# Turned halves split and joined behind the new state on VectorE, and ranks 5 to 7 turned by transfer

## The chip, the core and the metric

The kernel runs on one core of one Trainium2 chip. The core has TensorE (matmul), VectorE, ScalarE, GpSimd and SyncE, whose queue SP issues the DMAs. The profile calls them PE (PEld is its weight load), DVE, ACT, POOL and SP. The metric is the device time of one execution in microseconds, the median of several runs. All times below are microseconds unless marked ns.

## The reference

64 graphs of 128 nodes with 128 features go through five layers of a gated graph network with one set of GRU weights; the result is added to the input and normalised by row.

```python
A = (adj != 0).astype(x.dtype)
h = x
for l in range(weight.shape[0]):            # 5 layers
    m = jnp.einsum('bnd,de->bne', h, weight[l])
    agg = jnp.einsum('bij,bid->bjd', A, m)
    h = _gru_cell(agg, h, w_ih, w_hh, b_ih, b_hh)
...
# _gru_cell: r = sigmoid(i_r + h_r); z = sigmoid(i_z + h_z)
#            n = tanh(i_n + r * h_n); h = (1 - z) * n + z * h
x = _layernorm(x + h * mask[..., None], axis=-1)
```

## The kernel before

**Tiles and steps.** Four graphs make a tile of 128 x 512, features on partitions; there are 16 tiles and 80 steps, one layer of one tile each. `step_order` lays the steps out over five lanes, so that neighbouring steps belong to different tiles. Tiles 0 to 4 end in steps 20 to 24, the next six in 49 to 54, the last five in 75 to 79. The rank of a tile is its place in that order.

**One step.** States are held scaled, in two fp16 parts (`h_parts`), whose node-major form (`h_nodes`) comes by a DMA transpose that SP issues (`to_nodes`). TensorE makes, three passes each, `P_r`, `P_hn` and `P_z` from the old state, then `P_agg` of the next step, and adds the aggregate's part (`g_hi`, `g_lo`) to `P_r`, `P_in` and `P_z`. ScalarE does the r gate (L533), the z gate (L524), tanh (L538) and the casts `g_hi` (L545) and state high (L554). VectorE does, in the order of its loop at L916: `minus_change` of the step before (L670), `t_sb` (L685), `g_lo` of the next step (L696), the candidate (L691) and the new state of the step before (L677). GpSimd does `e_sb`, which is z times the old state (L993), and the state's low part (L1001).

**What sets the order.** Each engine runs its own program, written out by hand, and waits on semaphores. Tables keyed by step say what else a step holds: `ADJACENCY` (VectorE makes a tile's fp16 adjacency, L701), `START` (ScalarE scales a tile's start, L558), `PRODUCTS` (GpSimd, small columns), and the tables for finished tiles.

**Finished tiles.** A finished state is feature-major fp32 and must be turned to node-major. Ranks 0 to 4 (below `BY_TRANSFER`) go by a transfer: in the step of `SPLIT_UP` ScalarE copies the upper 16-bit halves (`split_up`, L577) and VectorE the lower ones (`split_down`, L752); SP transposes both by DMA in the next step (`turn_halves`, L343); two steps after the split GpSimd and VectorE join them (`join_up` L1024, `join_down` L758). Ranks 5 to 10 are turned by TensorE behind the step that `TURN` names (`turn`, L404); the last five likewise, near the end. Then ScalarE unscales (`unscale`, L591), GpSimd adds the input (`residual`, L1030), VectorE takes row statistics (`row_stats`, L776), two graphs at the step's start and two at its end. `norm_stage` computes the reciprocal deviations of a batch of ranks (`NORM_BATCHES`) in 12 small stages that `CHAIN` hands to steps, two a step; GpSimd normalises (L1036, `NORMALIZE` gives the columns per step) and SP stores.

Of the kernel before, what the change touches and what calls it, by code (L numbers as in the profile page):

```python
# [31 lines left out]
def gated_graph_layers(  # L32
# [51 lines left out]
    def done(step):  # L84
# [8 lines left out]
    PEAKS = {14: 4, 17: 5, 23: 6, 25: 7}  # L93
    EXPS = {14: 4, 17: 5, 23: 6, 25: 7}
    SIGMAS = {15: 4, 18: 5, 24: 6, 26: 7}
    PRODUCTS = {17: 4, 20: 5, 27: 6, 28: 7}
    START = {16: 5, 17: 6, 19: 7, 21: 8, 22: 9, 23: 10, 29: 11, 32: 12, 35: 13, 38: 14, 41: 15}
    ADJACENCY = {9: 5, 10: 6, 11: 7, 14: 8, 15: 9, 16: 10, 27: 11, 28: 12, 31: 13, 33: 14, 34: 15}
    FOLD = {6: 2, 8: 3, 10: 4}
    FOLD_HIGH = {0: 1, 7: 2, 9: 3, 11: 4}  # L100
# [6 lines left out]

    SPLIT_UP = {24: 0, 27: 1, 30: 2, 33: 3, 36: 4}  # L110
    BY_TRANSFER = 5
    TURN = {51: 5, 53: 6, 55: 7, 57: 8, 59: 9, 61: 10}
    TURN_EARLY = {77: 11, 78: 12, 79: 13}
    UNSCALE = {27: (0, (0, 1)), 28: (0, (2, 3)), 30: (1, (0, 1)), 31: (1, (2, 3)), 33: (2, (0, 1)), 34: (2, (2, 3)),
               36: (3, (0, 1)), 37: (3, (2, 3)), 39: (4, (0, 1)), 40: (4, (2, 3))}
    for _rank, _slot in ((5, 52), (6, 54), (7, 56), (8, 58), (9, 60), (10, 62)):
        UNSCALE[_slot] = (_rank, (0, 1, 2, 3))
    UNSCALE_LATE = {77: 11, 78: 12, 79: 13}
    RESIDUAL = {30: 0, 33: 1, 36: 2, 39: 3, 42: 4, 53: 5, 55: 6, 57: 7, 59: 8, 61: 9, 63: 10, 78: 11, 79: 12, 80: 13}
    STATS = {31: 0, 34: 1, 37: 2, 40: 3, 43: 4, 54: 5, 56: 6, 58: 7, 60: 8, 62: 9, 64: 10}  # L120

    NORM_BATCHES = [(0, 5), (5, 11), (11, 14), (14, 16)]
    NORM_BATCH_OF = [b for b, (r0, r1) in enumerate(NORM_BATCHES) for _ in range(r0, r1)]
    CHAIN = {44: (0, 0), 45: (0, 2), 46: (0, 4), 47: (0, 6), 48: (0, 8), 49: (0, 10),
             65: (1, 0), 66: (1, 2), 67: (1, 4), 68: (1, 6), 69: (1, 8), 70: (1, 10)}
    CHAIN_STAGES = 12

    ROOTED = len(NORM_BATCHES) - 2
    ROOTED_STAGES = 8
    NORMALIZE = {}  # L130
    _counts = {50: 3, 51: 3, 52: 3, 53: 1, 54: 3, 55: 1, 56: 3, 57: 1, 58: 2,
               72: 3, 73: 3, 74: 3, 75: 3, 76: 3, 77: 4, 78: 3, 79: 2}
    _next = 0
    for _slot, _count in _counts.items():
        NORMALIZE[_slot] = range(_next, _next + _count)
# [16 lines left out]
    with ctx:  # L152
# [365 lines left out]
        def _(act):  # L518
# [98 lines left out]
            for s in range(STEPS):  # L617
# [48 lines left out]
        def _(dve):  # L666
# [118 lines left out]
            def norm_stage(batch, i):  # L785
# [40 lines left out]
                                                         op0=ALU.mult, op1=ALU.mult)  # L826
                ins.then_inc(s_chain if i < CHAIN_STAGES - 1 else s_rstd, 1)

            def rooted_stage(batch, i):
                r0, r1 = NORM_BATCHES[batch]  # L830
                c = slice(r0 * PER_TILE, r1 * PER_TILE)
                if i < 3:
                    norm_stage(batch, i)
                    return
                if i == 4:
                    dve.wait_ge(s_root, batch - ROOTED + 1)
                else:
                    dve.wait_ge(s_chain, chained(batch) + i - (i > 4))
                if i == 3:
                    nc.vector.reciprocal(inverse[:, c], row_sum[:, c]).then_inc(s_inverse, 1)  # L840
                elif i == 4:
                    nc.vector.tensor_tensor(newton[:, c], rstd[:, c], rstd[:, c], ALU.mult).then_inc(s_chain, 1)
                elif i == 5:
                    nc.vector.scalar_tensor_tensor(out=half[:, c], in0=newton[:, c], scalar=-0.5 / C, in1=row_sum[:, c],
                                                   op0=ALU.mult, op1=ALU.mult).then_inc(s_chain, 1)
                elif i == 6:
                    nc.vector.scalar_tensor_tensor(out=rstd[:, c], in0=half[:, c], scalar=1.5, in1=rstd[:, c],
                                                   op0=ALU.add, op1=ALU.mult).then_inc(s_chain, 1)
                else:
                    nc.vector.scalar_tensor_tensor(out=shift[:, c], in0=mean_sum[:, c], scalar=-0.5, in1=rstd[:, c],  # L850
                                                   op0=ALU.mult, op1=ALU.mult).then_inc(s_rstd, 1)
# [64 lines left out]
            for s in range(END):  # L916
                if s == 1:
                    peaks_of(P_in[1], 3)
                    exponents(3)
                    sigmas(3)  # L920
                if 1 <= s < RAMP:
                    aggregate_low(s)
                if s >= 1:
                    minus_change(s - 1)
                if 1 <= s < LANES - 1:
                    adjacency(s + 1)
                if s in FOLD_LOW:
# [12 lines left out]
                if s in EXPS:  # L940
                    exponents(EXPS[s])
                if s in SIGMAS:
                    sigmas(SIGMAS[s])
                if s in CHAIN:
                    batch, first = CHAIN[s]
                    for i in (first, first + 1):
                        norm_stage(batch, i)
                if s in SPLIT_UP:
                    split_down(SPLIT_UP[s])
                if s - 2 in SPLIT_UP:  # L950
                    join_down(SPLIT_UP[s - 2])
# [34 lines left out]
        def _(pool):  # L986
# [64 lines left out]
            for s in range(END + 1):  # L1051
# [54 lines left out]
```

## Time and profile before

| | us |
|---|---|
| median of 3 runs | 387.11 (386.88 to 387.18) |
| profiled execution | 387.14 |
| its span | 385.3 |
| PE busy | 362.1 (94%) |
| DVE busy | 319.9 (83%) |
| ACT busy | 292.1 (76%) |
| POOL busy | 250.9 (65%) |

The span runs from the first to the last instruction; the profiled execution's own time holds 1.8 us more around it. Busy times are sums over a whole engine and don't tell which engine is waited for in a given stretch. Matmul lengths are modelled and overlap, so the distance from one matmul's start to that of the same matmul a step later is what tells a step's length. The chain that ended last is 76% PE and 9% DVE. TensorE's granted clock is 0.987 of full speed in the mean (2.4 GHz, the upper of its two levels, but for the ends).

### The profile page before, as it was taken

The page shows a single profiled execution, that of the slowest core. Times are in us where ns is not written, and L with a number is a line of the kernel's source. Part 1 is how long each engine was busy: PE and PEld are TensorE (multiplying, and loading weights), DVE is VectorE, ACT ScalarE, POOL GpSimd, SP SyncE. Part 2 cuts the span into 40 slices and gives each one's busy share as a digit, 9 for nine tenths or more (in the row PEclk, how much of TensorE's full clock was granted, in tenths as well). Part 3 has the DMA queues.
Part 4 walks back from the last instruction along what each step waited for, and adds up shares of the span by engine and source line. Part 5 has one row for each costly group of instructions (what it writes and reads, how often), then busy time and mean ns, then how long its engine had stood idle before and what let it go on. Part 6 is the DMA issues. An engine that isn't in the chain of part 4 may idle for free.

```text
span 385.3 us, 6865 instructions
## 1 busy us (share of the span) xinstructions
PE 362.1 (94%) x2159; PEld 185.2 (48%) x2159; DVE 319.9 (83%) x633; ACT 292.1 (76%) x499; POOL 250.9 (65%) x273
## 2 busy tenths in 40 slices
PE   1999999999999999999999999999999999999950
PEld 1544555555555554444455545555555555555520
DVE  7989888889898888988898878778877888777785
ACT  3677777868888788888897777888888677776773
POOL 1795655556575577667666555888866655588773
PEclk9999999999999999999999999999999999999995
DMA  8668655444555865676624332354342233324314
GB/s 242 145 103 182 124 120 120 86 110 111 130 127 127 139 136 117 149 141 122 132 55 79 60 55 56 69 122 84 83 83 56 54 61 75 61 54 111 90 46 137
DMA packets 123476, 40.00 MB, mean 104 GB/s; under 512 B 89904, under 2 KB 123312, under 8 KB 123440
## 3 DMA queue, kind: packets, MB, share of 16 engines
q1 hardware_dynamic: 122912, 39.31, 49.0%
q8 instruction: 17, 0.28, 0.3%
q10 hardware_dynamic: 528, 0.26, 0.2%
q14 instruction: 19, 0.16, 0.1%
HBM read 13.34 MB, written 4.19 MB: 46 GB/s over the span
## 4 chain that ended last, share of the span: by engine, by line
PE 76%; DVE 9%; issue 5%; ACT 3%; POOL 3%; DMA 1%; SPq 0%; DVEq 0%; ACTq 0%; POOLq 0%
PE P_r L373 8%; PE P_r L375 7%; PE P_r L374 7%; PE P_z L374 7%; PE P_z L375 7%; PE P_z L373 7%; PE P_agg L390 4%; PE P_agg L388 4%; PE P_hn L373 4%; PE P_in L373 4%; PE P_in L375 4%; PE P_in L374 4%; PE P_hn L374 4%; PE P_hn L375 4%; DVE t_sb L685 2%
## 5 line engine op out<-in xcount | busy, mean ns | idle before, releaser
L993 POOL TENSOR_TENSOR e_sb<-z_sb,hT 128x512 f32<-128x512 f32 x80 | 101.7, 1272 | 101.7 <-ACT z_sb L524 101.6
L1001 POOL TENSOR_TENSOR h_parts<-hT,h_parts 128x512 f16<-128x512 f32 x79 | 91.3, 1157 | 22.4 <-ACT h_parts L554 21.3
L524 ACT ACTIVATE z_sb<-P_z,bias_rz,scale 128x512 f32<-128x512 f32 x80 | 62.2, 778 | 53.5 <-PE P_z L375 53.2
L685 DVE SCALAR_TENSOR_TENSOR t_sb<-P_hn,scale,r_sb 128x512 f32<-128x512 f32 x80 | 60.0, 750 | 42.6 <-ACT r_sb L533 42.4
L538 ACT ACTIVATE P_in<-P_in,columns_sb,scale 128x512 f32<-128x512 f32 x80 | 59.8, 748 | 13.7 <-DVE P_in L691 13.2
L533 ACT ACTIVATE r_sb<-P_r,bias_rz,scale 128x512 f32<-128x512 f32 x80 | 62.3, 778 | 8.8 <-PE P_r L375 6.2
L670 DVE SCALAR_TENSOR_TENSOR P_in<-z_sb,P_in 128x512 f32<-128x512 f32 x80 | 55.4, 693 | 13.6 <-ACT P_in L538 13.3
L677 DVE SCALAR_TENSOR_TENSOR hT<-P_in,scale,e_sb 128x512 f32<-128x512 f32 x80 | 59.2, 741 | 0.3 <-POOL e_sb L993 0.3
L691 DVE TENSOR_TENSOR P_in<-P_in,t_sb 128x512 f32<-128x512 f32 x80 | 55.3, 691 | 0.4
L696 DVE TENSOR_TENSOR g_lo<-P_agg,g_hi 128x512 f16<-128x512 f32 x80 | 54.4, 680 | 0.0
L545 ACT CAST g_hi<-P_agg 128x512 f16<-128x512 f32 x80 | 46.3, 579 | 2.2 <-PE P_agg L390 2.2
L554 ACT CAST h_parts<-hT 128x512 f16<-128x512 f32 x76 | 46.3, 610 | 0.0
L390 PE MATMUL P_agg<-A,h_nodes 128*128 128x128 f16 x320 | 44.7, 220 | 0.0
L388 PE MATMUL P_agg<-A,h_nodes 128*128 128x128 f16 x320 | 44.7, 220 | 0.0
L390 PEld LDWEIGHTS P_agg<-A,h_nodes 128*128 128x128 f16 x320 | 31.5, 99 | 9.3
L388 PEld LDWEIGHTS P_agg<-A,h_nodes 128*128 128x128 f16 x320 | 31.5, 99 | 9.2
L373 PE MATMUL P_r<-g_hi,u_hi 128*128 128x512 f16 x80 | 30.4, 380 | 1.3 <-DVE g_lo L696 1.3
L373 PE MATMUL P_in<-g_hi,u_hi 128*128 128x512 f16 x80 | 30.3, 379 | 0.2 <-DVE hT L677 0.2
L373 PE MATMUL P_hn<-h_parts,whh_hi 128*128 128x512 f16 x80 | 30.4, 380 | 0.0
L373 PE MATMUL P_r<-h_parts,whh_hi 128*128 128x512 f16 x80 | 30.4, 380 | 0.0
L374 PE MATMUL P_hn<-h_parts,whh_hi 128*128 128x512 f16 x80 | 30.3, 379 | 0.0
L375 PE MATMUL P_hn<-h_parts,whh_lo 128*128 128x512 f16 x80 | 30.3, 379 | 0.0
(138 smaller groups left out, 708.0 us busy)
## 6 DMA issues: line engine op xcount, KB each, us to landing
adj_sb<-in_adj SPq DMA_DIRECT2D x16, 256.0 KB, 3.3
nodes<-in_x SPq DMA_DIRECT2D x16, 256.0 KB, 3.2
out_h<-nodes SPq DMA_DIRECT2D x15, 256.0 KB, 2.5
hT<-in_xT SPq DMA_DIRECT2D x12, 256.0 KB, 3.3
h_nodes<-h_parts SPq DMA_TRANSPOSE x79, 3.1
raw<-in_xT SPq DMA_DIRECT2D x4, 256.0 KB, 5.5
w_sb<-in_w_T SPq DMA_DIRECT2D x1, 384.0 KB, 3.5
wT_sb<-in_weightT SPq DMA_DIRECT2D x1, 320.0 KB, 5.0
```

The costliest lines, as they stand in the source:

```text
L373: nc.tensor.matmul(bank[:, :], w_hi, m_hi, start=first, stop=False)
L374: nc.tensor.matmul(bank[:, :], w_hi, m_lo, start=False, stop=False)
L375: return nc.tensor.matmul(bank[:, :], w_lo, m_hi, start=False, stop=last)
L388: nc.tensor.matmul(graph(P_agg[step % 2], q), graph(hi(h_nodes[b]), q), graph(A[t], q), start=True, stop=False)
L390: mm = nc.tensor.matmul(graph(P_agg[step % 2], q), graph(lo(h_nodes[b]), q), graph(A[t], q), start=False, stop=True)
L524: nc.scalar.activation(z_sb[step % 2][:, :], P_z[:, :], ACT.Sigmoid, bias=column(bias_rz, 1), scale=scale_col(step, OUT)).then_inc(s_zsig, 1)
L533: nc.scalar.activation(r_sb[step % 2][:, :], P_r[:, :], ACT.Sigmoid, bias=column(bias_rz, 0), scale=scale_col(step, OUT)).then_inc(s_rsig, 1)
L538: nc.scalar.activation(P_in[step % 2][:, :], P_in[step % 2][:, :], ACT.Tanh, bias=column(columns_sb, BIH + GN), scale=scale_col(step, OUT) ...
L677: nc.vector.scalar_tensor_tensor(out=hT[TILE[step]][:, :], in0=P_in[step % 2][:, :], scalar=scale_col(step, NEG), in1=e_sb[step % 2][:, :] ...
L685: nc.vector.scalar_tensor_tensor(out=t_sb[step % 2][:, :], in0=P_hn[:, :], scalar=scale_col(step, BHN), in1=r_sb[step % 2][:, :], op0=ALU. ...
L993: nc.gpsimd.tensor_tensor(e_sb[step % 2][:, :], z_sb[step % 2][:, :], hT[TILE[step]][:, :], ALU.mult).then_inc(s_e, 1)
L1001: nc.gpsimd.tensor_tensor(lo(h_parts[buf(step)]), hT[TILE[step]][:, :], hi(h_parts[buf(step)]), ALU.subtract).then_inc(s_hlo, 1)
```

## The change

On VectorE the calls of `split_down` and `join_down` stand behind the new state instead of in front of the candidate. `SPLIT_UP` gets ranks 5 to 7 (steps 51, 54, 57) and `BY_TRANSFER` is 8; `TURN` keeps ranks 8 to 10, in steps 62, 64 and 66. Ranks 0 to 4 are unscaled four and five steps after the split instead of three and four. The start scalings of tiles 11 to 15 and two sets of products move to steps 42 to 47. Ranks 5 to 10 are normalised in two batches of three; the second one's stages stand in up to three places of a step (`chain_part`). The normalisations per step in 71 to 79 change from 0, 3, 3, 3, 3, 3, 4, 3, 2 to 3, 3, 3, 3, 3, 3, 3, 2, 1.

```diff
@@ -93,8 +93,8 @@
     PEAKS = {14: 4, 17: 5, 23: 6, 25: 7}
     EXPS = {14: 4, 17: 5, 23: 6, 25: 7}
     SIGMAS = {15: 4, 18: 5, 24: 6, 26: 7}
-    PRODUCTS = {17: 4, 20: 5, 27: 6, 28: 7}
-    START = {16: 5, 17: 6, 19: 7, 21: 8, 22: 9, 23: 10, 29: 11, 32: 12, 35: 13, 38: 14, 41: 15}
+    PRODUCTS = {17: 4, 20: 5, 46: 6, 47: 7}
+    START = {16: 5, 17: 6, 19: 7, 21: 8, 22: 9, 23: 10, 42: 11, 43: 12, 44: 13, 45: 14, 46: 15}
     ADJACENCY = {9: 5, 10: 6, 11: 7, 14: 8, 15: 9, 16: 10, 27: 11, 28: 12, 31: 13, 33: 14, 34: 15}
     FOLD = {6: 2, 8: 3, 10: 4}
     FOLD_HIGH = {0: 1, 7: 2, 9: 3, 11: 4}
@@ -107,29 +107,33 @@
 
 
 
-    SPLIT_UP = {24: 0, 27: 1, 30: 2, 33: 3, 36: 4}
-    BY_TRANSFER = 5
-    TURN = {51: 5, 53: 6, 55: 7, 57: 8, 59: 9, 61: 10}
+    SPLIT_UP = {24: 0, 27: 1, 30: 2, 33: 3, 36: 4, 51: 5, 54: 6, 57: 7}
+    BY_TRANSFER = 8
+    TURN = {62: 8, 64: 9, 66: 10}
     TURN_EARLY = {77: 11, 78: 12, 79: 13}
-    UNSCALE = {27: (0, (0, 1)), 28: (0, (2, 3)), 30: (1, (0, 1)), 31: (1, (2, 3)), 33: (2, (0, 1)), 34: (2, (2, 3)),
-               36: (3, (0, 1)), 37: (3, (2, 3)), 39: (4, (0, 1)), 40: (4, (2, 3))}
-    for _rank, _slot in ((5, 52), (6, 54), (7, 56), (8, 58), (9, 60), (10, 62)):
-        UNSCALE[_slot] = (_rank, (0, 1, 2, 3))
+    UNSCALE = {63: (8, (0, 1, 2, 3)), 65: (9, (0, 1, 2, 3)), 67: (10, (0, 1, 2, 3))}
+    for _slot, _rank in SPLIT_UP.items():
+        UNSCALE[_slot + 4] = (_rank, (0, 1))
+        UNSCALE[_slot + 5] = (_rank, (2, 3))
     UNSCALE_LATE = {77: 11, 78: 12, 79: 13}
-    RESIDUAL = {30: 0, 33: 1, 36: 2, 39: 3, 42: 4, 53: 5, 55: 6, 57: 7, 59: 8, 61: 9, 63: 10, 78: 11, 79: 12, 80: 13}
-    STATS = {31: 0, 34: 1, 37: 2, 40: 3, 43: 4, 54: 5, 56: 6, 58: 7, 60: 8, 62: 9, 64: 10}
-
-    NORM_BATCHES = [(0, 5), (5, 11), (11, 14), (14, 16)]
+    RESIDUAL = {30: 0, 33: 1, 36: 2, 39: 3, 42: 4, 57: 5, 60: 6, 63: 7, 64: 8, 66: 9, 68: 10, 78: 11, 79: 12, 80: 13}
+    STATS = {31: 0, 34: 1, 37: 2, 40: 3, 43: 4, 58: 5, 61: 6, 64: 7, 65: 8, 67: 9, 69: 10}
+
+
+    NORM_BATCHES = [(0, 5), (5, 8), (8, 11), (11, 14), (14, 16)]
     NORM_BATCH_OF = [b for b, (r0, r1) in enumerate(NORM_BATCHES) for _ in range(r0, r1)]
-    CHAIN = {44: (0, 0), 45: (0, 2), 46: (0, 4), 47: (0, 6), 48: (0, 8), 49: (0, 10),
-             65: (1, 0), 66: (1, 2), 67: (1, 4), 68: (1, 6), 69: (1, 8), 70: (1, 10)}
+    CHAIN = {44: (0, (), (0, 1), ()), 45: (0, (), (2, 3), ()), 46: (0, (), (4, 5), ()), 47: (0, (), (6, 7), ()),
+             48: (0, (), (8, 9), ()), 49: (0, (), (10, 11), ()),
+             65: (1, (), (0, 1), ()), 66: (1, (), (2, 3), ()), 67: (1, (), (4, 5), ()), 68: (1, (), (6, 7), ()),
+             69: (1, (), (8, 9), ()), 70: (1, (), (10, 11), ()),
+             71: (2, (0,), (1,), (2,)), 72: (2, (3,), (4,), (5,)), 73: (2, (6,), (7,), (8,)), 74: (2, (9,), (10,), (11,))}
     CHAIN_STAGES = 12
 
     ROOTED = len(NORM_BATCHES) - 2
     ROOTED_STAGES = 8
     NORMALIZE = {}
     _counts = {50: 3, 51: 3, 52: 3, 53: 1, 54: 3, 55: 1, 56: 3, 57: 1, 58: 2,
-               72: 3, 73: 3, 74: 3, 75: 3, 76: 3, 77: 4, 78: 3, 79: 2}
+               71: 3, 72: 3, 73: 3, 74: 3, 75: 3, 76: 3, 77: 3, 78: 2, 79: 1}
     _next = 0
     for _slot, _count in _counts.items():
         NORMALIZE[_slot] = range(_next, _next + _count)
@@ -825,6 +829,10 @@
                     ins = nc.vector.scalar_tensor_tensor(out=shift[:, c], in0=mean_sum[:, c], scalar=-0.5, in1=rstd[:, c],
                                                          op0=ALU.mult, op1=ALU.mult)
                 ins.then_inc(s_chain if i < CHAIN_STAGES - 1 else s_rstd, 1)
+
+            def chain_part(entry, part):
+                for i in entry[part]:
+                    norm_stage(entry[0], i)
 
             def rooted_stage(batch, i):
                 r0, r1 = NORM_BATCHES[batch]
@@ -930,6 +938,8 @@
                     peaks_of(P_T, PEAKS[s])
                 if s in STATS:
                     row_stats(STATS[s], (0, 1))
+                if s in CHAIN:
+                    chain_part(CHAIN[s], 1)
                 reset_hidden(s)
                 if RAMP - 1 <= s < STEPS - 1:
                     aggregate_low(s + 1)
@@ -942,22 +952,22 @@
                 if s in SIGMAS:
                     sigmas(SIGMAS[s])
                 if s in CHAIN:
-                    batch, first = CHAIN[s]
-                    for i in (first, first + 1):
-                        norm_stage(batch, i)
+                    chain_part(CHAIN[s], 2)
+                candidate(s)
+                if s >= 1:
+                    new_state(s - 1)
                 if s in SPLIT_UP:
                     split_down(SPLIT_UP[s])
                 if s - 2 in SPLIT_UP:
                     join_down(SPLIT_UP[s - 2])
-                candidate(s)
-                if s >= 1:
-                    new_state(s - 1)
                 if s == END - 2:
                     row_stats(11, (0, 1, 2, 3))
                 if s in LARGEST:
                     largest(LARGEST[s])
                 if s in STATS:
                     row_stats(STATS[s], (2, 3))
+                if s in CHAIN:
+                    chain_part(CHAIN[s], 3)
             minus_change(END - 1)
             new_state(END - 1)
             row_stats(13, (0, 1, 2, 3))
```

VectorE, steps 30 and 31 before (L685 `t_sb`, L696 `g_lo`, L752 the split, L691 the candidate, L677 the new state, L670 `minus_change`, L776 row statistics):

```order
L685 SCALAR_TENSOR_TENSOR t_sb<-P_hn,scale,r_sb 128x512
L696 TENSOR_TENSOR g_lo<-P_agg,g_hi 128x512
L752 COPY split<-hT 128x512
L691 TENSOR_TENSOR P_in<-P_in,t_sb 128x512
L677 SCALAR_TENSOR_TENSOR hT<-P_in,scale,e_sb 128x512
L670 SCALAR_TENSOR_TENSOR P_in<-z_sb,P_in 128x512
L776 BN_STATS stats<-nodes 128x6 x2
L685 SCALAR_TENSOR_TENSOR t_sb<-P_hn,scale,r_sb 128x512
L696 TENSOR_TENSOR g_lo<-P_agg,g_hi 128x512
```

The same place now; the lines are those of the changed kernel (L689 `t_sb`, L756 the split, L681 the new state):

```order
L689 SCALAR_TENSOR_TENSOR t_sb<-P_hn,scale,r_sb 128x512
L700 TENSOR_TENSOR g_lo<-P_agg,g_hi 128x512
L695 TENSOR_TENSOR P_in<-P_in,t_sb 128x512
L681 SCALAR_TENSOR_TENSOR hT<-P_in,scale,e_sb 128x512
L756 COPY split<-hT 128x512
L674 SCALAR_TENSOR_TENSOR P_in<-z_sb,P_in 128x512
L780 BN_STATS stats<-nodes 128x6 x2
L689 SCALAR_TENSOR_TENSOR t_sb<-P_hn,scale,r_sb 128x512
L700 TENSOR_TENSOR g_lo<-P_agg,g_hi 128x512
```

The split has moved behind two instructions, from in front of the candidate to in front of `minus_change`.

TensorE at the end of step 51 before (`P_z`, the turn of rank 5 into `P_T`, the next step's `P_r`):

```order
L373 MATMUL P_z<-g_hi,u_hi 128x512
L374 MATMUL P_z<-g_lo,u_hi 128x512
L375 MATMUL P_z<-g_hi,u_lo 128x512
L404 MATMUL P_T<-ident,hT 128x128 x4
L373 MATMUL P_r<-h_parts,whh_hi 128x512
```

And now:

```order
L377 MATMUL P_z<-g_hi,u_hi 128x512
L378 MATMUL P_z<-g_lo,u_hi 128x512
L379 MATMUL P_z<-g_hi,u_lo 128x512
L377 MATMUL P_r<-h_parts,whh_hi 128x512
L378 MATMUL P_r<-h_parts,whh_hi 128x512
```

The four fp32 transposes are gone here; the next step's `P_r` follows `P_z`.

GpSimd, steps 78 to 80 before (`e_sb` L993, the residual L1030, normalisations L1036):

```order
L993 TENSOR_TENSOR e_sb<-z_sb,hT 128x512
L1030 TENSOR_TENSOR nodes<-plain,nodes 128x512
L1036 TENSOR_SCALAR nodes<-nodes,rstd,shift 128x128 x3
L993 TENSOR_TENSOR e_sb<-z_sb,hT 128x512
L1030 TENSOR_TENSOR nodes<-plain,nodes 128x512
L1036 TENSOR_SCALAR nodes<-nodes,rstd,shift 128x128 x2
L1030 TENSOR_TENSOR nodes<-plain,nodes 128x512
L993 TENSOR_TENSOR e_sb<-z_sb,hT 128x512
L1030 TENSOR_TENSOR nodes<-plain,nodes 128x512
```

And now (L1003, L1040, L1046):

```order
L1003 TENSOR_TENSOR e_sb<-z_sb,hT 128x512
L1040 TENSOR_TENSOR nodes<-plain,nodes 128x512
L1046 TENSOR_SCALAR nodes<-nodes,rstd,shift 128x128 x2
L1003 TENSOR_TENSOR e_sb<-z_sb,hT 128x512
L1040 TENSOR_TENSOR nodes<-plain,nodes 128x512
L1046 TENSOR_SCALAR nodes<-nodes,rstd,shift 128x128
L1040 TENSOR_TENSOR nodes<-plain,nodes 128x512
L1003 TENSOR_TENSOR e_sb<-z_sb,hT 128x512
L1040 TENSOR_TENSOR nodes<-plain,nodes 128x512
```

Steps 78 and 79 hold one normalisation less each, in front of the last `e_sb`.

## Rows read from the trace of the kernel before

**Rows 1.** Timeline, TensorE: start and length in us, engine, line, operation, out<-in, shapes.

```profile
104.97 0.38 PE L375 MATMUL P_r<-h_parts,whh_lo 128*128 128x512 f16 x1
...
109.30 0.38 PE L375 MATMUL P_r<-h_parts,whh_lo 128*128 128x512 f16 x1
...
152.89 0.38 PE L375 MATMUL P_r<-h_parts,whh_lo 128*128 128x512 f16 x1
...
189.19 0.38 PE L375 MATMUL P_r<-h_parts,whh_lo 128*128 128x512 f16 x1
...
241.17 0.38 PE L375 MATMUL P_r<-h_parts,whh_lo 128*128 128x512 f16 x1
...
245.93 0.38 PE L375 MATMUL P_r<-h_parts,whh_lo 128*128 128x512 f16 x1
```

**Rows 2.** Waits, 126 to 200 us: who for whom, us in total, times, longest.

```profile
PEld P_hn L373 <- DVE t_sb L685: 3.6, 10, 0.5
...
PEld P_r L373 <- DVE g_lo L696: 2.1, 8, 0.3
```

**Rows 3.** Waits of the whole span, ScalarE's z gate.

```profile
ACT z_sb L524 <- PE P_z L375: 53.2, 62, 1.2
```

**Rows 4.** Timeline, a free step (20 to 21), all engines.

```profile
104.82 0.78 ACT L524 ACTIVATE z_sb<-P_z,bias_rz,scale 128x512 f32<-128x512 f32 x1 [0.46 <-PE P_z L375]
...
105.67 1.27 POOL L993 TENSOR_TENSOR e_sb<-z_sb,hT 128x512 f32<-128x512 f32 x1 [1.86 <-ACT z_sb L524]
...
106.90 1.16 POOL L1001 TENSOR_TENSOR h_parts<-hT,h_parts 128x512 f16<-128x512 f32 x1
...
107.58 0.75 DVE L685 SCALAR_TENSOR_TENSOR t_sb<-P_hn,scale,r_sb 128x512 f32<-128x512 f32 x1 [0.40 <-ACT r_sb L533]
...
108.84 0.69 DVE L691 TENSOR_TENSOR P_in<-P_in,t_sb 128x512 f32<-128x512 f32 x1
...
109.51 0.38 PE L373 MATMUL P_hn<-h_parts,whh_hi 128*128 128x512 f16 x1
```

**Rows 5.** Timeline, late steps (32 to 35), VectorE and TensorE.

```profile
161.31 0.75 DVE L685 SCALAR_TENSOR_TENSOR t_sb<-P_hn,scale,r_sb 128x512 f32<-128x512 f32 x1 [0.48 <-ACT r_sb L533]
...
162.57 0.45 DVE L758 COPY plain<-halves 128x512 uint16<-128x512 uint16 x1
...
162.91 0.70 DVE L691 TENSOR_TENSOR P_in<-P_in,t_sb 128x512 f32<-128x512 f32 x1
...
164.44 0.69 DVE L670 SCALAR_TENSOR_TENSOR P_in<-z_sb,P_in 128x512 f32<-128x512 f32 x1 [0.17 <-ACT P_in L538]
...
165.74 0.75 DVE L685 SCALAR_TENSOR_TENSOR t_sb<-P_hn,scale,r_sb 128x512 f32<-128x512 f32 x1 [0.60 <-ACT r_sb L533]
...
170.05 0.48 DVE L776 BATCH_NORM_STATS2 stats<-nodes 128x6 f32<-128x128 f32 x2
...
170.74 0.75 DVE L685 SCALAR_TENSOR_TENSOR t_sb<-P_hn,scale,r_sb 128x512 f32<-128x512 f32 x1 [0.22 <-ACT r_sb L533]
...
171.55 0.39 PE L373 MATMUL P_hn<-h_parts,whh_hi 128*128 128x512 f16 x1
```

**Rows 6.** Timeline, step 4, GpSimd and VectorE.

```profile
30.60 1.15 POOL L1001 TENSOR_TENSOR h_parts<-hT,h_parts 128x512 f16<-128x512 f32 x1
30.65 1.38 DVE L701 TENSOR_SCALAR A<-adj_sb 128x512 f16<-128x512 f32 x1
```

**Rows 7.** Timeline, last steps, GpSimd, ScalarE and VectorE.

```profile
369.15 0.88 POOL L1036 TENSOR_SCALAR nodes<-nodes,rstd,shift 128x128 f32<-128x128 f32 x2
...
370.13 0.78 ACT L524 ACTIVATE z_sb<-P_z,bias_rz,scale 128x512 f32<-128x512 f32 x1 [0.65 <-PE P_z L375]
...
371.22 1.27 POOL L993 TENSOR_TENSOR e_sb<-z_sb,hT 128x512 f32<-128x512 f32 x1
...
372.58 0.75 DVE L677 SCALAR_TENSOR_TENSOR hT<-P_in,scale,e_sb 128x512 f32<-128x512 f32 x1 [0.30 <-POOL e_sb L993]
```

**Rows 8.** DMA issues: operation, count, KB each, median us to landing.

```profile
halves<-split SPq DMA_TRANSPOSE x5, 3.6
```

## The prediction

> **What bounds the kernel now.** I read the times of one recurring matmul first, to have the length of every step. The last matmul that adds the old state into `P_r` comes every 4.33 us in a step where nothing waits (104.97 to 109.30) [rows 1]; within it TensorE has no gap, so TensorE sets the pace, 80 steps of it. Two stretches are longer. Steps 31 to 38 take 189.19 - 152.89 = 36.30 us, where 8 x 4.33 = 34.64: 1.66 us are lost [rows 1]. And a step that ends in a turn on TensorE takes 245.93 - 241.17 = 4.76, so a turn costs 0.43; there are six of them (steps 51, 53, ... 61) [rows 1].
>
> Then I read the waits of the first stretch, to see who holds TensorE there. Weight loads of `P_hn` wait for VectorE's `t_sb` ten times, those of `P_r` for its `g_lo` eight times [rows 2]. So VectorE is late there. The timeline of a late step shows why. From `t_sb` to the next `t_sb` it takes 165.74 - 161.31 = 4.43, more than TensorE's 4.33 [rows 5]. The ring is `t_sb`, `g_lo`, the copy of the turned halves, candidate, tanh, state cast, r gate, `t_sb`. The copy starts at 162.57 and the candidate 0.34 later: without it the ring is 4.09, and loses nothing. Every copy and every adjacency instruction in front of the candidate puts 0.34 into it, and lateness adds up until it reaches TensorE.
>
> How much lateness TensorE bears: in a free step `P_hn` starts 109.51 - 107.58 = 1.93 after `t_sb` [rows 4]; where it waits, 171.55 - 170.74 = 0.81 [rows 5]. The slack is 1.12 us.
>
> **The change part by part.**
>
> *Three turns leave TensorE* (ranks 5, 6, 7): 3 x 0.43 = 1.29 us. TensorE binds there, nothing covers it, so all of it comes off, if what takes their place stays off the path.
>
> *Ten copies move from in front of the candidate to behind the new state; six are new there* (steps 51 to 59). The ring then holds at most an adjacency instruction: 4.09 + 0.34 = 4.43 in steps 27, 28, 31, 33 and 34, and 4.09 in the others, which gives back 0.24 a step. What the copy delays now is `minus_change`, and by it the next `t_sb`. In the late step it would stand between the new state and 164.44: candidate 162.91, two instructions of 0.63 (1.26 for two from 107.58 to 108.84 [rows 4]) bring 164.17, the copy's 0.34 bring 164.51. So 0.07 if the copy runs at once.
>
> It won't always run at once. A VectorE instruction of this fast kind, 0.45 long alone [rows 5], took 1.38 us where GpSimd was at work: it started at 30.65, GpSimd's subtraction ran from 30.60 to 31.75, and it ended at 32.03, 0.28 behind that [rows 6]. The hole between `g_lo` and candidate is one in which GpSimd mostly waits; behind the new state it is busy. In a free step `e_sb` runs from 105.67 to 106.94 and `h_parts` from 106.90 to 108.06 [rows 4]. A copy that waits for `e_sb` ends at 107.22; the next instruction starts 0.11 before a copy's end (163.02 against 162.91 [rows 5]), so `minus_change` is at 107.11 and `t_sb` 0.63 later at 107.74, 0.16 behind 107.58. With two row statistics between (0.48 [rows 5]; after the splits of steps 30, 33, 36 and 57) it is 0.64 late. If it waits for `h_parts` too, it is 108.06 + 0.17 + 0.63 = 108.86: 1.28 late, 1.76 with statistics. The ends are thus 0 and 1.28 (1.76). I take 0.16 (0.64): the row shows a wait for one running instruction.
>
> The Trainium skill (SBUF — State Buffer, Who interferes with whom) says that VectorE's two-port copies and GpSimd exclude each other for one whole instruction, and the second to issue blocks fully. Only a lock that is free between two GpSimd instructions lets the copy in before `h_parts`; by that rule the cost is the 0.16 that I take, not 1.28. The row of 1.38 agrees as to the blocking; of two operations without a gap it says nothing.
>
> This lateness isn't a sum over copies, since `e_sb` follows the z gate, and so TensorE: each copy sets `t_sb` to at most 0.16 or 0.64 behind its free place. The ring can add 0.10 in an adjacency step (0.34 - 0.24). From 0.64 in step 31: 0.74, then 0.50, 0.60, 0.64 again with step 33's statistics, 0.74. That is below 1.12, so TensorE never waits and the 1.66 us come back. In steps 51 to 59 the ring has no insert at all and the peak is 0.64.
>
> *The halves' transfer* starts when the later split is done, now 107.22 - 104.82 = 2.40 behind the z gate. It lands 3.6 later [rows 8], at 6.0; GpSimd's joining copy stands behind `h_parts` of the step after next, 108.06 - 104.82 + 4.33 = 7.57. It has 1.6 to spare. The SP queue holds the next state transfer behind it for about a microsecond; that is used a good two steps later.
>
> *Edits costed at nothing.* Five start scalings go from steps 29 to 41 to steps 42 to 46, the unscalings one step later, so that ScalarE never has two extras in a step; ScalarE waits 53.2 us for TensorE in front of 62 z gates, 0.86 each [rows 3], which covers one extra of about 0.7. Without cover the z gate would be late by that and have to overrun the slack of about a microsecond. Three joining copies and the small products on GpSimd lie in front of `e_sb`, which the new state needs only behind the next candidate, 108.84 - 106.94 = 1.9 later [rows 4]. The second norm batch becomes two of 12 columns, twelve more tiny VectorE steps in steps 71 to 74, where VectorE has no copies.
>
> *Tail.* The last new state waited 0.30 for `e_sb` [rows 7]. One of the two normalisations before it in step 79 goes (0.88 / 2 = 0.44). `e_sb` starts 0.85 behind the z gate at the earliest (104.82 to 105.67), 370.13 + 0.85 = 370.98 instead of 371.22. I take 0.24; the ends are 0 and 0.30.
>
> Sum: 1.66 + 1.29 + 0.24 = 3.19. The profiled execution took 387.14 (span 385.3 and 1.8 around it; 0.03 over the median of the runs): 387.14 - 3.19 = 383.95, so 383.9.
>
> **The rivals.**
>
> *The copies wait out both GpSimd operations where VectorE is not late.* For it: the two stand without a gap in a free step (106.94, 106.90). Against it: where VectorE is late there is a gap, since the state cast comes late too. It would hit seven copies, those of steps 24, 51, 53, 54, 56, 57 and 59: six by 1.28 - 1.12 = 0.16 and one by 1.76 - 1.12 = 0.64, 1.60 together: 385.5.
>
> *The stall stays.* If the amount of VectorE's work decides and not its place, the 1.66 stays and the turns and the tail alone count: 387.14 - 1.53 = 385.6. For it: the copies stay on VectorE. Against it: idle time of 0.17 and 0.60 in the late step [rows 5].
>
> *Slower.* All 16 copies wait out both operations and TensorE pays each time: 12 x 0.16 + 4 x 0.64 = 4.48, so 388.4. It decides when the copies' waits reach 3.19 us in sum, 0.2 a copy. Against it stands the gap of the late steps, in which ten of the copies lie.
>
> *The change doesn't do what it says for ranks 5 to 7*: a halves' transfer later than 1.6 us blocks GpSimd's joining copy, and TensorE waits for what is behind it: about 387.
>
> **How the numbers follow.** Forecast 0.64, copies behind both operations 0.16, stall stays 0.08, late transfer 0.05, slower 0.07. What a measurement here can tell from no change is 0.2%, 0.8 us. Faster: the first three, less a little, 0.86; same 0.07; slower 0.07. The low end is 383.5, the tail's full 0.30 and a few tenths of steps I counted as free; the high end of 386.0 takes in the two rivals at 385.5 and 385.6.
>
> **What would show it.** Right: `P_r` rows 4.33 apart in steps 31 to 62, with 4.76 only behind the turns of steps 62, 64 and 66; copies behind the new state of 0.4 to 1.3 us that end 0.28 behind an `e_sb`; `t_sb` with no weight load waiting for it. Wrong: copies of over 2 us, weight loads of `P_hn` waiting for `t_sb` in steps 51 to 60, or GpSimd waiting for a transfer in front of a joining copy.

## The result and the profile after

| | before | after |
|---|---|---|
| median of the runs (range) | 387.11 (386.13 to 387.34) | 384.51 (383.68 to 384.99) |
| profiled execution, span | 387.14, 385.3 | 384.50, 382.7 |

Seven runs each; the ratio is 0.9938, 95% interval 0.9926 to 0.995. The change makes the kernel faster by 2.6 us (1.9 to 2.9 by the interval), 0.6 less than forecast. Among all runs below, one of the kernel before (439.4) and one of the kernel with the ScalarE edits undone (2186.88) are far slower than the rest; the ratios leave them out, and the two medians that hold them would be 0.1 lower at most without them.

The step lengths come first, as in [rows 1]: the same matmul of the profile after, at the starts of steps 31, 39, 51, 62, 73 and 76 (start and length in us, engine, line, operation, output<-inputs, shapes).

```profile
152.77 0.38 PE L379 MATMUL P_r<-h_parts,whh_lo 128*128 128x512 f16 x1
...
187.42 0.38 PE L379 MATMUL P_r<-h_parts,whh_lo 128*128 128x512 f16 x1
...
239.40 0.38 PE L379 MATMUL P_r<-h_parts,whh_lo 128*128 128x512 f16 x1
...
287.05 0.38 PE L379 MATMUL P_r<-h_parts,whh_lo 128*128 128x512 f16 x1
...
336.01 0.38 PE L379 MATMUL P_r<-h_parts,whh_lo 128*128 128x512 f16 x1
...
349.42 0.38 PE L379 MATMUL P_r<-h_parts,whh_lo 128*128 128x512 f16 x1
```

| steps, `P_r` to `P_r` | before | after | difference | forecast |
|---|---|---|---|---|
| 31 to 39, the stall | 36.30 | 34.65 | -1.65 | -1.66 |
| 51 to 62, the turns of ranks 5 to 7 | 50.26 | 47.65 | -2.61 | |
| 62 to 67, the turns of ranks 8 to 10 | 21.66 | 22.97 | +1.31 | -1.29 with the row above |
| 73 to 76, the new batch's stages | 13.00 | 13.41 | +0.41 | 0 |
| 79 to the end of the span | 19.4 | 19.4 | 0 | -0.24 |
| 23 to 79, all | 247.83 | 245.30 | -2.53 | -2.95 |

Before step 23 the two executions differ by 0.13 (its `P_r` stands at 118.13 before and at 118.00 after); later kernels scatter there from 117.15 to 118.42. Nearly all of this scatter lies in front of the first step, whose `P_r` comes between 13.00 and 14.29 in the ten profiles. So kernels are compared below from step 23 to step 79 where tenths matter. Steps 31 to 38 have the free length of 8 x 4.33, and the six turns' 4.76 is left behind steps 62, 64 and 66 alone.

The waits of the profile after, 120 to 200 us (who for whom: us in total, times, longest), are the answer to [rows 2]. The view has no row of a weight load that waits for `t_sb` or `g_lo` (nor has that of 235 to 290 us, with the six new copies), and TensorE is the engine waited for again: 15 z gates wait for it here, where 4 did before.

```profile
ACT z_sb L528 <- PE P_z L379: 8.8, 15, 1.2
```

The timeline after of step 30, with the split of rank 2 at its new place, on VectorE and GpSimd:

```profile
153.09 0.74 DVE L681 SCALAR_TENSOR_TENSOR hT<-P_in,scale,e_sb 128x512 f32<-128x512 f32 x1
...
153.47 1.27 POOL L1003 TENSOR_TENSOR e_sb<-z_sb,hT 128x512 f32<-128x512 f32 x1 [0.53 <-ACT z_sb L528]
153.75 1.27 DVE L756 COPY split<-hT 128x512 uint16<-128x512 uint16 x1
...
154.70 1.34 POOL L1011 TENSOR_TENSOR h_parts<-hT,h_parts 128x512 f16<-128x512 f32 x1
154.94 0.68 DVE L674 SCALAR_TENSOR_TENSOR P_in<-z_sb,P_in 128x512 f32<-128x512 f32 x1
...
155.94 0.72 DVE L689 SCALAR_TENSOR_TENSOR t_sb<-P_hn,scale,r_sb 128x512 f32<-128x512 f32 x1
```

`e_sb` ends at 153.47 + 1.27 = 154.74, the split at 155.02, 0.28 behind it. GpSimd's `h_parts` stands ready and follows without a gap, yet the copy gets in between the two; `h_parts` lasts 1.34 instead of 1.16 [rows 4]. All 16 copies end 0.28 to 0.33 behind an `e_sb`. In nine of them `h_parts` stands ready like this and lasts 1.34 or 1.36, among them all seven that the first rival names; in the other seven it comes later or is held for 0.1 at most. `t_sb` starts 155.94 - 152.77 = 3.17 behind its `P_r` row here, with two row statistics in between, where it is 2.61 in a free step (104.97 to 107.58 [rows 1, 4]). Behind a copy without statistics it is 2.78 to 2.81 in steps 51 to 60, and 3.39 at most anywhere between steps 23 and 62. The lengths of the copies after (count: shortest, median and longest in ns, first and last start in us):

```profile
L756 DVE COPY split<-hT x8: 501/1250/1282, 127.7 to 270.7; 128x512 uint16<-128x512 uint16 x8
...
L762 DVE COPY plain<-halves x8: 754/1140/1525, 136.7 to 279.5; 128x512 uint16<-128x512 uint16 x8
```

What was lost is in steps 73 to 75. The timeline after, of the second batch's stages that stand behind `minus_change`:

```profile
329.63 1.16 POOL L1011 TENSOR_TENSOR h_parts<-hT,h_parts 128x512 f16<-128x512 f32 x1 [0.31 <-ACT h_parts L558]
329.66 1.17 DVE L796 SCALAR_TENSOR_TENSOR square_sum<-stats 128x12 f32<-128x12 f32 x1
...
334.35 1.16 POOL L1011 TENSOR_TENSOR h_parts<-hT,h_parts 128x512 f16<-128x512 f32 x1 [0.69 <-ACT h_parts L558]
334.37 1.16 DVE L810 TENSOR_SCALAR rstd<-row_sum 128x12 int32<-128x12 int32 x1
...
335.45 0.74 DVE L689 SCALAR_TENSOR_TENSOR t_sb<-P_hn,scale,r_sb 128x512 f32<-128x512 f32 x1
...
339.97 0.74 DVE L689 SCALAR_TENSOR_TENSOR t_sb<-P_hn,scale,r_sb 128x512 f32<-128x512 f32 x1
```

A stage of 12 columns takes 0.17 or less elsewhere in the same batch and 1.16 here: it starts 0.02 or 0.03 behind the start of `h_parts`, ends with it, and `t_sb` stands behind it. In step 73 `t_sb` starts 339.97 - 336.01 = 3.96 behind its `P_r` row. In steps 71 to 74 it is 0.98, 1.17, 1.35 and 1.52 later than in a free step; from the second on that is more than the slack of 1.12, and the steps behind those take 4.36, 4.52 and 4.53. TensorE's weight loads wait for `t_sb` and `g_lo` just there, in the waits after, 325 to 350 us:

```profile
PEld P_hn L377 <- DVE t_sb L689: 1.5, 4, 0.5
...
PEld P_r L377 <- DVE g_lo L700: 0.8, 3, 0.3
```

In the tail the last new state does come without a wait, 2.90 sooner than in [rows 7] where the last `P_r` (365.96 before, 363.30 after) is 2.66 sooner, so the 0.24 were there. Then they go. After, VectorE and GpSimd (L681 the new state, L1040 the residual of rank 14, L796 the first stage of the norm of ranks 11 to 13):

```profile
369.68 0.75 DVE L681 SCALAR_TENSOR_TENSOR hT<-P_in,scale,e_sb 128x512 f32<-128x512 f32 x1
...
370.71 1.26 POOL L1040 TENSOR_TENSOR nodes<-plain,nodes 128x512 f32<-128x512 f32 x1 [1.11 <-ACT plain L595]
371.25 0.76 DVE L796 SCALAR_TENSOR_TENSOR square_sum<-stats 128x12 f32<-128x12 f32 x1
...
378.12 0.17 DVE L858 SCALAR_TENSOR_TENSOR shift<-mean_sum,rstd 128x8 f32<-128x8 f32 x1
```

And the same before:

```profile
373.37 1.26 POOL L1030 TENSOR_TENSOR nodes<-plain,nodes 128x512 f32<-128x512 f32 x1 [0.88 <-ACT plain L591]
...
374.14 0.52 DVE L792 SCALAR_TENSOR_TENSOR square_sum<-stats 128x12 f32<-128x12 f32 x1
...
380.78 0.17 DVE L850 SCALAR_TENSOR_TENSOR shift<-mean_sum,rstd 128x8 f32<-128x8 f32 x1
```

The residual starts 7.41 behind the last `P_r` in both, and L796 (L792 before; 0.76, before 0.52) ends with it; the last `shift` starts 14.82 behind that `P_r` both times. Coming sooner only made the wait longer.

### The profile page after: what moved, and what is told of

It reads as the page before. It is cut to its first block, busy times and chain, and to the rows that moved or that the text cites. A ratio compares the mean times of both kernels' runs of the same rounds, so it can differ in the third digit from the quotient of the medians.

```text
span 382.7 us, 6888 instructions
## 1 busy us (share of the span) xinstructions
PE 359.8 (94%) x2147; PEld 184.2 (48%) x2147; DVE 335.1 (88%) x653; ACT 295.3 (77%) x502; POOL 255.5 (67%) x276
## 4 chain that ended last, share of the span: by engine, by line
PE 87%; DVE 8%; ACT 2%; issue 1%; DMA 1%; DVEq 0%; SPq 0%; ACTq 0%
PE P_r L377 9%; PE P_r L379 9%; PE P_r L378 9%; PE P_z L379 9%; PE P_z L378 9%; PE P_z L377 9%; PE P_agg L394 4%; PE P_agg L392 4%; PE P_hn L377 4%; PE P_in L378 4%; PE P_in L377 4%; PE P_in L379 4%; PE P_hn L379 4%; PE P_hn L378 4%; DMA w_sb<-in_w_T 1%
## 5 line engine op out<-in xcount | busy, mean ns | idle before, releaser
L1003 POOL TENSOR_TENSOR e_sb<-z_sb,hT 128x512 f32<-128x512 f32 x80 | 101.9, 1273 | 95.6 <-ACT z_sb L528 95.4
L1011 POOL TENSOR_TENSOR h_parts<-hT,h_parts 128x512 f16<-128x512 f32 x79 | 93.3, 1181 | 21.1 <-ACT h_parts L558 19.9
L689 DVE SCALAR_TENSOR_TENSOR t_sb<-P_hn,scale,r_sb 128x512 f32<-128x512 f32 x80 | 59.8, 748 | 29.9 <-ACT r_sb L537 29.5
L674 DVE SCALAR_TENSOR_TENSOR P_in<-z_sb,P_in 128x512 f32<-128x512 f32 x80 | 55.3, 691 | 8.9 <-ACT P_in L542 8.3
L681 DVE SCALAR_TENSOR_TENSOR hT<-P_in,scale,e_sb 128x512 f32<-128x512 f32 x80 | 59.3, 741 | 0.1
L695 DVE TENSOR_TENSOR P_in<-P_in,t_sb 128x512 f32<-128x512 f32 x80 | 55.2, 690 | 0.4
L377 PE MATMUL P_r<-h_parts,whh_hi 128*128 128x512 f16 x80 | 30.3, 379 | 0.0
L378 PE MATMUL P_r<-h_parts,whh_hi 128*128 128x512 f16 x80 | 30.3, 379 | 0.0
L379 PE MATMUL P_r<-h_parts,whh_lo 128*128 128x512 f16 x80 | 30.3, 379 | 0.0
```

Source lines behind the costliest of these rows:

```text
L377: nc.tensor.matmul(bank[:, :], w_hi, m_hi, start=first, stop=False)
L378: nc.tensor.matmul(bank[:, :], w_hi, m_lo, start=False, stop=False)
L379: return nc.tensor.matmul(bank[:, :], w_lo, m_hi, start=False, stop=last)
L681: nc.vector.scalar_tensor_tensor(out=hT[TILE[step]][:, :], in0=P_in[step % 2][:, :], scalar=scale_col(step, NEG), in1=e_sb[step % 2][:, :] ...
L689: nc.vector.scalar_tensor_tensor(out=t_sb[step % 2][:, :], in0=P_hn[:, :], scalar=scale_col(step, BHN), in1=r_sb[step % 2][:, :], op0=ALU. ...
L1003: nc.gpsimd.tensor_tensor(e_sb[step % 2][:, :], z_sb[step % 2][:, :], hT[TILE[step]][:, :], ALU.mult).then_inc(s_e, 1)
```

## The experiments

Theory: the place of the copies gave the 1.66, because behind the new state they wait for one GpSimd operation and TensorE doesn't notice; the missing 0.6 is the second batch's stages behind `h_parts` (0.42) and the tail's residual (0.24). Rivals: that something else of the change gave the 1.66 or took the 0.42, that a copy's wait costs TensorE part of its length, and that the ScalarE edits cost. The kernel before ran beside the experiments: 386.66 in the median beside "The move alone", "The rest without the move", "The ScalarE edits undone" and "All stages in the hole", 386.57 beside the other four.

**The move alone.** The kernel before, with only this:

```diff
+                candidate(s)
+                if s >= 1:
+                    new_state(s - 1)
                 if s in SPLIT_UP:
...
                     join_down(SPLIT_UP[s - 2])
-                candidate(s)
-                if s >= 1:
-                    new_state(s - 1)
```

> The kernel before with the one edit that the copies stand behind the new state; same ranks by transfer, same tables. My theory: the place alone takes the 1.66 us out of steps 31 to 38, 385.45; the copies end 0.28 us behind e_sb. Rival (ScalarE's start scalings and unscalings in the same steps, which the change also moved, are the cause): the stall stays, 387.1.

Measured 385.27, ratio 0.9959 (0.9944 to 0.9973). Steps 31 to 38 in its timeline:

```profile
152.28 0.38 PE L375 MATMUL P_r<-h_parts,whh_lo 128*128 128x512 f16 x1
...
186.93 0.38 PE L375 MATMUL P_r<-h_parts,whh_lo 128*128 128x512 f16 x1
```

34.65, as after, with all six turns still there (50.27 from step 51 to 62). The move alone gives the 1.66 (36.30 - 34.65 = 1.65).

**The rest without the move.** The kernel after, with the copies in front of the candidate again (the same diff, turned round).

> The changed kernel with the copies in front of the candidate again, all 16 of them. My theory: most of the stall of steps 31 to 38 returns, 1.2 to 1.7 us, 385.7 to 386.2; in steps 51 to 59, where no adjacency instruction stands in front of the candidate, nothing is lost and the three turns stay saved. Rival (ScalarE's extras): 384.5, no stall.

Measured 386.91, ratio 1.0004 (0.9994 to 1.0015): a miss, higher than the range. Steps 51 to 61 lose nothing (47.65), but the stall is 2.70 and not 1.66. Step 34 alone takes 6.03, where it is 4.96 in the kernel before. Its timeline (L1040 a residual, L705 adjacency, L756 the split, L695 the candidate):

```profile
166.41 1.27 POOL L1040 TENSOR_TENSOR nodes<-plain,nodes 128x512 f32<-128x512 f32 x1
...
167.28 0.69 DVE L705 TENSOR_SCALAR A<-adj_sb 128x512 f16<-128x512 f32 x1
167.65 1.44 POOL L1003 TENSOR_TENSOR e_sb<-z_sb,hT 128x512 f32<-128x512 f32 x1
...
167.89 1.49 DVE L756 COPY split<-hT 128x512 uint16<-128x512 uint16 x1
169.30 0.69 DVE L695 TENSOR_TENSOR P_in<-P_in,t_sb 128x512 f32<-128x512 f32 x1
```

The split comes 0.24 behind the start of `e_sb`, waits it out, and the candidate with it: 169.30, 1.41 behind the copy's start where it is 0.34 in [rows 5]. The same place in the kernel before (L591 an unscaling, L701 adjacency, L752 the split, L993 `e_sb`):

```profile
166.50 0.70 ACT L591 ACTIVATE plain<-plain,scale 128x128 f32<-128x128 f32 x2
...
167.00 0.68 DVE L701 TENSOR_SCALAR A<-adj_sb 128x512 f16<-128x512 f32 x1
...
167.60 0.41 DVE L752 COPY split<-hT 128x512 uint16<-128x512 uint16 x1
...
167.94 1.27 POOL L993 TENSOR_TENSOR e_sb<-z_sb,hT 128x512 f32<-128x512 f32 x1 [0.55 <-ACT z_sb L524]
```

There the adjacency waits for a residual just as long, but ScalarE unscales in front of the z gate, and so `e_sb` starts 0.34 behind the split. The change has moved that unscaling; `e_sb` follows the residual at once, in front of the split. In front of the candidate a copy is cheap only while it meets GpSimd idle, and a shift of a few tenths of a microsecond decides that.

**The ScalarE edits undone.** The kernel after, with the starts, products and unscalings of ranks 0 to 4 where they were:

```diff
-    START = {16: 5, ..., 42: 11, 43: 12, 44: 13, 45: 14, 46: 15}
+    START = {16: 5, ..., 29: 11, 32: 12, 35: 13, 38: 14, 41: 15}
...
-        UNSCALE[_slot + 4] = (_rank, (0, 1))
+        UNSCALE[_slot + (3 if _rank < 5 else 4)] = (_rank, (0, 1))
```

> The changed kernel with the start scalings, the products and the unscalings of ranks 0 to 4 in the steps in which they were before. My theory: ScalarE waits for TensorE in front of the z gate long enough, so nothing changes, 384.5, steps 31 to 38 at 4.33 us. Rival (two ScalarE extras in a step make the z gate and what follows late): some or all of the 1.66 us return, up to 386.2.

Measured 384.56, ratio 0.9935 (0.9919 to 0.9951); 245.29 from step 23 to 79, where the kernel after has 245.30. With the copies behind the new state these edits neither cost nor give anything; with the copies in the old place the moved unscaling is what lengthens step 34 above, as its rows read.

**Copies that don't wait.** The kernel after, each copy written as a maximum over one element:

```diff
-                nc.vector.tensor_copy(lo(split[rank % 2]), lower_halves(hT[RANKED[rank]])).then_inc(s_split_down, 1)
+                nc.vector.tensor_reduce(lo(split[rank % 2]), lower_halves(hT[RANKED[rank]]).rearrange("p (c k) -> p c k", k=1), AX.X,
+                                        ALU.max).then_inc(s_split_down, 1)
```

> The changed kernel with VectorE's 16 copies written as a maximum over one element, which does not use the fast form. My theory (the fast copies exclude GpSimd, and wait for e_sb): these take a constant 0.7 us or so, start while e_sb runs and don't end 0.28 behind it, and GpSimd's h_parts behind them take 1.16 again instead of 1.34; the time stays 384.5, because the lateness of the copies never reached TensorE. Rival (the waits behind e_sb cost time): some tenths below 384.5.

Measured 383.93, ratio 0.9934 (0.9921 to 0.9947); 245.31 from step 23 to 79. The split of step 30 in its timeline (L1005 is `e_sb`):

```profile
152.62 1.27 POOL L1005 TENSOR_TENSOR e_sb<-z_sb,hT 128x512 f32<-128x512 f32 x1 [0.71 <-ACT z_sb L528]
152.79 0.68 DVE L756 TENSOR_REDUCE split<-hT 128x512 uint16<-128x512 uint16 x1
...
153.38 0.69 DVE L674 SCALAR_TENSOR_TENSOR P_in<-z_sb,P_in 128x512 f32<-128x512 f32 x1
```

It runs for 0.68 inside `e_sb` and `minus_change` follows 0.59 behind its start, where after it was 1.19. All `h_parts` behind these copies last 1.15 to 1.17 again. The median is 0.58 below the kernel after, as the rival has it, but that lies in front of the first step: its `P_r` comes at 13.00 in the profile here and at 13.85 in that of the kernel after, and from step 23 on nothing is gained. The waits behind `e_sb` cost the kernel after nothing.

**Two copies for one.** The kernel after, each copy preceded by one into a spare buffer that nothing reads:

```diff
+                nc.vector.tensor_copy(spare[rank][:, :], lower_halves(hT[RANKED[rank]]))
                 nc.vector.tensor_copy(lo(split[rank % 2]), lower_halves(hT[RANKED[rank]])).then_inc(s_split_down, 1)
```

> The changed kernel with every one of the 16 copies preceded by a second one of the same size into a spare buffer that nothing reads: the price of a later minus_change. If both copies run in one go behind e_sb, minus_change is 0.34 later than now, 0.50 (0.98 with statistics) behind its free place, still under the slack of 1.12, and the time stays 384.5. If GpSimd's h_parts gets in between the two, minus_change is more than 1.28 (1.76) late and TensorE waits 0.3 to 0.8 us for each: several us more, 388 or above.

Measured 387.63, ratio 1.0031 (1.0017 to 1.0045), 3.42 more than after from step 23 to 79. The pair of step 51 (L757, L758; L1006 `e_sb`, L1014 `h_parts`):

```profile
246.38 1.27 POOL L1006 TENSOR_TENSOR e_sb<-z_sb,hT 128x512 f32<-128x512 f32 x1 [0.49 <-ACT z_sb L529]
246.67 1.25 DVE L757 COPY spare<-hT 128x512 uint16<-128x512 uint16 x1
...
247.60 1.33 POOL L1014 TENSOR_TENSOR h_parts<-hT,h_parts 128x512 f16<-128x512 f32 x1
247.85 1.38 DVE L758 COPY split<-hT 128x512 uint16<-128x512 uint16 x1
```

The first copy comes in behind `e_sb`, `h_parts` behind that copy, and the second copy waits `h_parts` out: the engines alternate. Three of the 16 pairs go so, at 126.93, 246.67 and 268.71, all where VectorE is not late; the others run on together. Here TensorE pays: steps 26 to 30 take 5.17, 5.26, 4.51, 4.44 and 4.44, steps 35 and 36 4.43 and 4.76, steps 53 and 58 4.67 and 4.73. Behind the second and third of these pairs `t_sb` starts 4.09 and 4.14 behind its `P_r` row, 0.36 and 0.41 beyond a free step's 2.61 and the slack of 1.12, and the next step is longer by 0.34 and 0.40. So neither number of the expectation came, since few pairs straddle `h_parts`, but the slack is real, and one copy is within it.

**All stages in the hole.** The kernel after, the second batch's three stages of a step in front of the candidate:

```diff
-             71: (2, (0,), (1,), (2,)), 72: (2, (3,), (4,), (5,)), ...
+             71: (2, (), (0, 1, 2), ()), 72: (2, (), (3, 4, 5), ()), ...
```

> The changed kernel with the second norm batch's stages all in front of the candidate, three a step in steps 71 to 74. My theory: the stages that stand right behind minus_change wait for GpSimd's h_parts (1.16 us instead of 0.16), and that costs the 0.42 us of steps 73 to 75; in front of the candidate GpSimd is idle, so these steps are 4.33 us again and the time is about 0.4 below the changed kernel's, 384.1. Rival (twelve more VectorE instructions are too much in these steps, wherever they stand): steps of 4.5 us remain, 384.5.

Measured 388.75, ratio 1.0047 (1.003 to 1.0064): a miss by 4.6, and slower than before. Steps 72 to 75 take 5.19, 5.74, 5.74 and 5.75. In its timeline (L806 a stage, L695 the candidate):

```profile
331.79 1.26 POOL L1003 TENSOR_TENSOR e_sb<-z_sb,hT 128x512 f32<-128x512 f32 x1 [0.25 <-ACT z_sb L528]
331.80 1.28 DVE L806 SCALAR_TENSOR_TENSOR row_sum<-gap_square,square_sum 128x12 f32<-128x12 f32 x1
...
333.00 0.69 DVE L695 TENSOR_TENSOR P_in<-P_in,t_sb 128x512 f32<-128x512 f32 x1
```

The third stage starts 0.01 behind `e_sb` and holds the candidate for its whole length. The expectation took GpSimd to be idle there, as it mostly is earlier; three stages reach into the next `e_sb`.

**One in the hole, two behind the new state.**

```diff
-             71: (2, (0,), (1,), (2,)), 72: (2, (3,), (4,), (5,)), ...
+             71: (2, (), (0,), (1, 2)), 72: (2, (), (3,), (4, 5)), ...
```

> The changed kernel with the second batch's stages as one in front of the candidate and two behind the new state, none behind minus_change. My theory after the run with three in front of the candidate: a stage loses where it meets a GpSimd operation, and costs where it does so in front of the candidate or right in front of t_sb. Behind the new state the wait for e_sb is borne as the copies' is; steps 73 to 75 come back to 4.33 us, 384.1. Rival: the second of the two stages waits for h_parts, and steps of 4.5 us remain, 384.5.

Measured 383.94, ratio 0.9933 (0.9922 to 0.9944); 244.87 from step 23 to 79, 0.43 less than after, and steps 73 to 75 take 4.33 each. Its timeline (L1003 `e_sb`, L825 and L829 stages, L674 `minus_change`):

```profile
340.32 1.27 POOL L1003 TENSOR_TENSOR e_sb<-z_sb,hT 128x512 f32<-128x512 f32 x1 [0.28 <-ACT z_sb L528]
...
340.90 0.72 DVE L825 SCALAR_TENSOR_TENSOR rstd<-newton,rstd 128x12 f32<-128x12 f32 x1
...
341.74 0.69 DVE L674 SCALAR_TENSOR_TENSOR P_in<-z_sb,P_in 128x512 f32<-128x512 f32 x1
...
345.99 1.08 DVE L829 SCALAR_TENSOR_TENSOR shift<-mean_sum,rstd 128x12 f32<-128x12 f32 x1
```

The first stage still waits, 0.72 long until `e_sb` is done, but now in front of `minus_change`, where lateness is borne. Once, in step 75, the second stage waits `h_parts` out as the rival has it (1.08); `t_sb` is then 1.04 later than in a free step, under the slack, and the step stays at 4.33. The same stages cost 0.42 in one place and nothing in the other: this settles the 0.42.

**The tail's order, on top of that.** Three of the four folds of rank 15 in front of the first stage of the last batch but one, so that this comes behind the residual:

```diff
-            for b in range(PER_TILE):
-                rooted_stage(early, b)
-                finish(15, (b,))
-            row_stats(14, (0, 1))
+            finish(15, (0, 1, 2))
+            rooted_stage(early, 0)
+            finish(15, (3,))
+            rooted_stage(early, 1)
+            row_stats(14, (0,))
...
```

> The run before this one, and in the tail the first three parts of rank 15's last addition (L769) and two of rank 14's statistics stand in front of and between the first norm stages, so that VectorE doesn't wait for rank 14's residual on GpSimd in square_sum (0.76 us). My theory: the end comes 0.3 to 0.6 us sooner after the last step's P_r than 19.4, and the time is 383.6. Rival (the chain of stages itself is the bound in the tail, not VectorE's wait): 19.4 remains, 384.1.

Measured 383.21, ratio 0.9919 (0.9904 to 0.9934), the lowest median here. In its timeline (L796 the first stage, L659 normalisations):

```profile
369.48 1.26 POOL L1044 TENSOR_TENSOR nodes<-plain,nodes 128x512 f32<-128x512 f32 x1 [1.11 <-ACT plain L595]
...
371.06 0.17 DVE L796 SCALAR_TENSOR_TENSOR square_sum<-stats 128x12 f32<-128x12 f32 x1
...
373.66 2.42 ACT L659 ACTIVATE nodes<-nodes,shift,rstd 128x128 f32<-128x128 f32 x6 [1.06 <-DVE shift L858]
...
376.81 0.17 DVE L858 SCALAR_TENSOR_TENSOR shift<-mean_sum,rstd 128x8 f32<-128x8 f32 x1
```

The stage takes 0.17 instead of 0.76, but the last `shift` is 14.73 behind the last `P_r` (362.08), against 14.83 in the kernel above: 0.1 is gained, not the 0.3 to 0.6 of the expectation. The stage also stands behind three folds now, and starts 8.98 behind that `P_r`, where in the kernel after it started 7.95 behind and ended 8.71 behind its own. So the run doesn't show that the residual alone held the 0.24. What is late next, as the rows read, is ScalarE's second root, whose input is ready at 375.13 while six normalisations hold ScalarE until 376.08; in the kernel after it is the same (376.44 and 377.39). No kernel tried another order of these. The rest of the 0.7 between the medians of the last two kernels is within their scatter (383.37 to 384.4 and 382.76 to 384.4).

## Why the prediction was right, and where its size was off

- *The stall's 1.66.* Right, in cause and size: the move alone gives it, and without the move the rest of the change doesn't. One reading in it is too short. The 0.34 that each instruction puts into the ring is that of an idle GpSimd; three of the stall's instructions in front of the candidate met a residual on GpSimd, and the next one started 0.57 to 0.60 behind them (the adjacency of 167.00 above is one). This doesn't touch the sum, which took the stall as a whole.
- *Copies wait for one GpSimd operation, not two.* Right: 16 of 16 copies end 0.28 to 0.33 behind `e_sb`, for the 0.28 of [rows 6], and none waits for `h_parts`, though in nine it stood ready. It was the choice between 0.16 and 1.28, and it decided against the first rival.
- *The slack of 1.12 covers them.* Right: `t_sb` is 0.2 late behind a copy, 0.57 with statistics in step 58, and 0.78 at most, for the 0.16, 0.64 and 0.74 of the prediction. Making the copies independent of GpSimd gains nothing; doubling them costs 3.4, since three pairs then push `t_sb` past the slack. The slower rival needed all 16 copies to wait out both operations; none does, and its price of 388.4 was not tested.
- *Three turns, 1.29.* Right: 2.61 - 1.31 = 1.30. The halves' transfers now land 3.2 us after their issue, and no GpSimd joining copy holds TensorE in steps 51 to 61.
- *ScalarE's and GpSimd's moved edits, nothing.* Right for the copies' new place, by the kernel that undoes most of them.
- *"Twelve more tiny VectorE steps in steps 71 to 74, where VectorE has no copies", costed at nothing.* This is the term that was mis-sized: +0.42. They were taken as tiny (0.17 alone), not by what GpSimd runs when they start. The prediction had the very mechanism for the copies, and used it for the copies alone. Stages 0, 3, 6 and 9 stand behind `minus_change`, just where `h_parts` starts, take 1.16 and hold up `t_sb` behind them. The Trainium skill (SBUF — State Buffer, Who interferes with whom) says that a VectorE instruction with two inputs in SBUF contends with a GpSimd one that reads SBUF; the 1.17 of L796 beside `h_parts` agrees.
- *Tail, 0.24.* The step itself happened, and its effect was 0: `e_sb` was no longer last, but the next stage of the chain waits for the residual of rank 14, which did not move. The prediction named the wait that goes and not what is late next. That this one wait held the whole 0.24 is read from the rows and not shown by a run: the kernel without the wait gained 0.1.

Forecast 3.19; 3.19 - 0.42 - 0.24 = 2.53, the difference from step 23 to 79; with 0.13 of the start it is the 2.64 of the two profiled executions within rounding.

## What to carry to other kernels

Cost a VectorE instruction that can be shut out by GpSimd by what GpSimd runs at its place in the program, not by its length: one of 0.17 us took 1.16 here, about as long as a copy of 128 x 512 that waits (1.25). Where such a wait can't be avoided, put the instruction where the ring has slack behind it (here behind the new state) and not in front of what the bounding engine loads next. For each stall that goes, name what is late next before its time is counted.

## What the runs showed of the hardware beyond the prediction

- Stages of 128x12, with two inputs or with int32 operands, are held until GpSimd's tensor operation is done: 1.16 and 1.17 beside `h_parts`, 1.28 beside `e_sb`, 0.17 where GpSimd is idle.
- With both engines' instructions standing ready, the two alternate: in nine of the 16 a copy comes between two GpSimd operations that stood back to back, and the second of these is longer by 0.18 (1.34 for 1.16). With two copies in a row, GpSimd comes between them in three of the 16 pairs.
- The same move of 128x512 16-bit elements as a reduction over one element doesn't wait for GpSimd: 0.67 to 0.74, for 0.45 of the copy alone [rows 5] and 1.27 of the split of step 30 behind `e_sb`. The Trainium skill (SBUF — State Buffer, Who interferes with whom) says that `tensor_reduce` never contends on trn2, and the 0.68 inside `e_sb` agrees.
